# Three more units per batch of the first softmax turned by device memory and VectorE, straight into SBUF

## The diff under test

Units 1 to 6 of the first softmax go by device memory, in both batches. They land alternately in `xn` and in the second half of `f32s`. VectorE turns unit s-3 at the start of step s into a new tile in SBUF, `pt_raw`, one instruction of 128x1024, ahead of the maximum of unit s; ScalarE makes the high part at the start of step s; VectorE the low part right behind the maximum. `pt_raw` lies where `pt_lo` lies, so the subtraction is in place.

```diff
-DMA_CAM = ((2, 4, 6), (2, 4, 6))
+DMA_CAM = (1, 2, 3, 4, 5, 6)
...
+        with raw_pt:
+            pt_raw = sb("pt_raw", [P, 2, T, 2 * P], scope=raw_pt)
+        pt_lo = sb("pt_lo", [P, 2, T, 2 * P], F32R)
...
-                return 2 if t[0] == "p" and t[2] < T else t[2] % 2
+                return 2 - DMA_CAM.index(t[2]) % 2 if t[0] == "p" and t[2] < T else t[2] % 2
...
@@ ScalarE
+            def cam_high(b, u):
+
+                wait(act, camt_ready, b, cam_by(u))
+                A(unit_of(pt_hi, u), unit_of(pt_raw, u), ACT.Copy).then_inc(camhi_ready, 1)
...
                 for s in range(UNITS + 2):
+                    if s - 3 in DMA_CAM:
+                        cam_high(b, s - 3)
...
-                    if s - 3 < T and by_dma(b, s - 3):
-                        prob_high(b, s - 3)
@@ VectorE
+            def cam_turn(b, u):
+
+                d, count = back("p", b, u)
+                dve.wait_ge(probs_back[d], count)
+                if u >= 4:
+                    wait(dve, ctx_psum, b, (u - 4) // 2 + 1)
+                V.transpose(unit_of(pt_raw, u).rearrange("p t (i c) -> p i t c", i=Q),
+                            landing(d).rearrange("p (i t r) -> p i t r", i=Q, t=T)).then_inc(camt_ready, 1)
+
+            def cam_low(b, u):
+
+                wait(dve, camhi_ready, b, cam_by(u))
+                V.tensor_tensor(unit_of(pt_lo, u), unit_of(pt_raw, u), f(unit_of(pt_hi, u)), ALU.subtract)\
+                    .then_inc(camlo_ready, 1)
...
                 for s in range(UNITS + 2):
+                    if s - 3 in DMA_CAM:
+                        cam_turn(b, s - 3)
                     if s < UNITS - 1:
                         row_max(b, s)
+                    if s - 3 in DMA_CAM:
+                        cam_low(b, s - 3)
...
-                    if s - 3 < T and by_dma(b, s - 3):
-                        turn_probs(b, s - 3)
-                        prob_low(b, s - 3)
@@ TensorE, cam_context
-                wait(pe, ptlo_ready, b, 4 * p + 4)
+                for u in (2 * p, 2 * p + 1):
+                    if u in DMA_CAM:
+                        wait(pe, camlo_ready, b, cam_by(u))
+                    else:
+                        wait(pe, ptlo_ready, b, turned_by(u))
```

More of the change, by code:

```diff
@@ L27 @@
 TOGETHER = ((T, T + 1), (T + 2, T + 3), (T + 4,), (T + 5,))
-DMA_CAM = ((2, 4, 6), (2, 4, 6))
-TRIPS = ([("p", 0, u) for u in (*DMA_CAM[0], *DMA_UNITS)] + [("h", 0, 3), ("h", 1, 0), ("h", 1, 1)]
-         + [("p", 1, u) for u in (*DMA_CAM[1], *DMA_UNITS)] + [("h", 1, 3)])
+DMA_CAM = (1, 2, 3, 4, 5, 6)
+TRIPS = ([("p", 0, u) for u in (*DMA_CAM, *DMA_UNITS)] + [("h", 0, 3), ("h", 1, 0), ("h", 1, 1)]
+         + [("p", 1, u) for u in (*DMA_CAM, *DMA_UNITS)] + [("h", 1, 3)])
 C_CT, C_BQ, C_BK, C_BVC, C_BV, C_GATE, C_B1, C_W0, C_W1 = 0, 4, 6, 8, 9, 11, 12, 20, 21
@@ L41, in adaln_block_kernel @@
     ctx = ExitStack()
-    raw, raw_w1, raw_w2 = ExitStack(), ExitStack(), ExitStack()
+    raw, raw_w1, raw_w2, raw_pt = ExitStack(), ExitStack(), ExitStack(), ExitStack()
     with ctx:
@@ L110, in adaln_block_kernel @@
             wmod2_raw = sb("wmod2_raw", [P, EC, 4 * E], scope=raw)
-        pt_hi, pt_lo = (sb(f"pt_{n}", [P, 2, T, 2 * P], F32R) for n in ("hi", "lo"))
+        pt_hi = sb("pt_hi", [P, 2, T, 2 * P], F32R)
+        with raw_pt:
+            pt_raw = sb("pt_raw", [P, 2, T, 2 * P], scope=raw_pt)
+        pt_lo = sb("pt_lo", [P, 2, T, 2 * P], F32R)
         gt_hi, gt_lo = (a[:, :, :, :].rearrange("p a t n -> p (a t n)")
@@ L176, in adaln_block_kernel @@
         pnorm_ready = lsem("pnorm_ready", T)
-        t_psum = lsem("t_psum", 2 * UNITS - 2)
+        t_psum = lsem("t_psum", 2 * (UNITS - len(DMA_CAM)) - 2)
         apart_psum = lsem("apart_psum", 2)
-        pthi_ready = lsem("pthi_ready", 2 * UNITS)
-        ptlo_ready = lsem("ptlo_ready", 2 * UNITS)
+        pthi_ready = lsem("pthi_ready", 2 * (UNITS - len(DMA_CAM)))
+        ptlo_ready = lsem("ptlo_ready", 2 * (UNITS - len(DMA_CAM)))
+        camt_ready = lsem("camt_ready", len(DMA_CAM))
+        camhi_ready = lsem("camhi_ready", len(DMA_CAM))
+        camlo_ready = lsem("camlo_ready", len(DMA_CAM))
         ctx_psum = lsem("ctx_psum", T // 2)
@@ L246, in adaln_block_kernel, with turned_by, psum_by, cam_by @@
                       "wvp": wv_lo_ready, "gate": gate_copied, "row": row_added}
[L248 to L261, removed]
+        IN_BANKS = [u for u in range(UNITS) if u not in DMA_CAM]
+        def turned_by(u, g=1):
+            return 2 * IN_BANKS.index(u) + g + 1
+        def psum_by(u, g=1):
+            return 2 * [v for v in IN_BANKS if v != APART].index(u) + g + 1
+        def cam_by(u):
+            return DMA_CAM.index(u) + 1
+        def unit_of(a, u):
+            return a[:, (u // 2) % 2, :, (u % 2) * P:(u % 2 + 1) * P]
         T_JOBS = []
@@ L267, in adaln_block_kernel @@
                 T_JOBS += [(0, "mod", 1)]
-            T_JOBS += [(b, "p", 2 * u + g) for u in turn_order(b) if u != APART for g in range(2)] + [(b, "h", r) for r in range(4, 8)]
+            T_JOBS += [(b, "p", 2 * u + g) for u in IN_BANKS if u != APART for g in range(2)] + [(b, "h", r) for r in range(4, 8)]
         T_READ_OUT = {"p": ptlo_ready}
@@ L295, in read_out @@
                 s = qklo_ready
-            return s, b * per.get(s, 0) + (turned_by(b, k // 2, k % 2) if kind == "p" else k + 1)
+            return s, b * per.get(s, 0) + (turned_by(k // 2, k % 2) if kind == "p" else k + 1)
         def v_bank(b, t):
@@ L410, in send_probs, with landing_free @@
                 write_rows(TRIPS.index(("p", b, u)), prob[:, u % 3, :])
+            def landing_free(trip):
+                before = slot(trip)[1]
+                if before is None:
+                    return
+                kind, b, n = before
+                if kind == "h":
+                    wait(sp, ht_psum, b, 2 * n + 2)
+                elif n < T:
+                    wait(sp, camt_ready, b, cam_by(n))
+                else:
+                    wait(sp, t_psum, b, psum_by(n))
             def fetch_probs(b, u):
-                if by_dma(b, u - 2) and u not in (T, T + 1):
-                    wait(sp, t_psum, b, psum_by(b, u - 2))
-                elif u >= T:
+                landing_free(("p", b, u))
+                if u == T:
                     wait(sp, qklo_ready, b, 8)
-                elif b == 0:
+                if b == 0 and u == DMA_CAM[0]:
                     wait(sp, ht_psum, 0, 4)
@@ L426, in send_norm @@
                 write_rows(k, xn[:, :, :].rearrange("p t e -> p (t e)"))
[L427 to L431, removed]
+                landing_free(TRIPS[k])
                 read_rows(k)
             for b in range(B):
-                for units in (*((u,) for u in DMA_CAM[b]), *TOGETHER):
+                for units in (*((u,) for u in DMA_CAM), *TOGETHER):
                     for u in units:
@@ L693, in prob_high @@
                     else:
-                        wait(act, t_psum, b, psum_by(b, u, g))
+                        wait(act, t_psum, b, psum_by(u, g))
                     if b == 0 and u == 0:
@@ L708, in softmax_exp @@
                 elif u >= 3:
-                    wait(act, t_psum, b, psum_by(b, u - 3))
+                    wait(act, t_psum, b, psum_by(u - 3))
                 dst, src = prob[:, u % 3, :], s_ps[u % 2][:, :]
@@ L769, in _ @@
                 for s in range(UNITS + 2):
+                    if s - 3 in DMA_CAM:
+                        cam_high(b, s - 3)
                     if s - 2 in DMA_UNITS and s < UNITS - 1:
                         softmax_exp(b, s)
-                    if s >= 2 and not (s - 2 < T and by_dma(b, s - 2)):
+                    if s >= 2 and s - 2 not in DMA_CAM:
                         prob_high(b, s - 2)
@@ L944, in turn_norm @@
                 turn(("h", b, n), "h", (2 * n, 2 * n + 1), ht_psum)
+            def cam_turn(b, u):
[9 more added lines that the diff above has]
+                    .then_inc(camlo_ready, 1)
             def prob_low(b, u):
                 for g in range(2):
-                    wait(dve, pthi_ready, b, turned_by(b, u, g))
+                    wait(dve, pthi_ready, b, turned_by(u, g))
                     dst = (slice(None), (u // 2) % 2, slice(4 * g, 4 * g + 4), slice((u % 2) * P, (u % 2 + 1) * P))
@@ L1377, in attend @@
                 u = T + i
-                wait(pe, ptlo_ready, b, 2 * u + 2)
+                wait(pe, ptlo_ready, b, turned_by(u))
                 a_free(b, "pv", i)
```

## The program it belongs to

```python
h = _layernorm(x) * (1 + ca) + sa
base_A   = softmax(einsum('bsd,btd->bst', Q_cam, K_cam) * SCALE)        # 128 of 256 features
cam_ctx  = einsum('bst,btd->bsd', base_A, V_cam)
cam_bias = einsum('bsd,btd->bst', tanh(cam_ctx * cam_gate), K_cam) * (SCALE * layer_weight)
final_attn = softmax(attn_scores + cam_bias)
x = x + ga * (final_attn @ V @ c_proj_w + c_proj_b)
h = _layernorm(x) * (1 + cb) + sb
x = x + gb * (gelu(h @ proj1.T + proj1_bias) @ proj2.T + proj2_bias)
```

## Where the time went without the edit

| what | before |
|---|---|
| median of 3 runs | 300.14 us |
| the profiled execution, its span in the trace | 298.67 us, 296.8 us |
| TensorE busy (matmul) | 291.6 us, 98%, 1720 instructions |
| VectorE busy | 220.3 us, 74%, 431 |
| ScalarE busy | 161.6 us, 54%, 272 |
| GpSimd busy | 142.7 us, 48%, 185 |
| granted clock | 0.999 |
| maximum of a unit, `nmax` L956 | x32, 1215 ns |
| low part out of PSUM, `pt_lo` L950, 128x512 | x60, 683 ns |
| a subtraction out of SBUF, L987, 128x512 | x32, 766 ns |
| read back into `xn`, issue to landing | 3.2 us, median |

### Profiler output for the unedited kernel

One profiled execution on the slowest core, in us unless ns is written; L12 is line 12 of the kernel. 1 busy time (PEld: TensorE's weight loads), 2 busy tenths in 40 slices (PEclk: granted clock), 3 DMA queues, 4 the chain that ended last, 5 costly groups with the idle time before them and its releaser, 6 DMA issues.

```text
span 296.8 us, 4825 instructions
## 1 busy us (share of the span) xinstructions
PE 291.6 (98%) x1720; PEld 258.6 (87%) x1720; DVE 220.3 (74%) x431; ACT 161.6 (54%) x272; POOL 142.7 (48%) x185
## 2 busy tenths in 40 slices
PE   8999999999999999999999999999999999999995
PEld 7898988999988998888888888889998999888885
DVE  4796768787689989778975687697768995946632
ACT  2665766763443448616933686656443445924920
POOL 3435837497776548049033141564263145325523
PEclk9999999999999999999999999999999999999999
DMA  6991163358654000461231023346676200041002
GB/s 210 376 375 33 33 181 103 110 161 255 171 196 141 2 1 2 128 192 35 73 107 35 3 70 116 99 135 157 205 222 188 88 0 4 21 122 53 18 0 73
DMA packets 23864, 33.36 MB, mean 112 GB/s; under 512 B 2464, under 2 KB 19616, under 8 KB 23840
## 3 DMA queue, kind: packets, MB, share of 16 engines
q1 hardware_dynamic: 23840, 33.05, 36.7%
HBM read 18.89 MB, written 13.63 MB: 110 GB/s over the span
## 4 chain that ended last, share of the span: by engine, by line
PE 66%; DVE 14%; ACT 6%; DMA 5%; issue 4%; POOL 2%; SPq 2%; DVEq 0%; ACTq 0%; POOLq 0%
PE a_ps L1411 9%; PE s_ps L210 8%; PE s_ps L212 7%; PE s_ps L211 7%; PE a_ps L210 7%; PE a_ps L212 7%; PE a_ps L211 6%; DVE nmax L956 5%; DMA f32s<-turned 4%; PE a_ps L1410 4%; ACT prob L713 4%; DVE pt_lo L950 3%; DVE t_ps L934 2%; SPq L397 2%; PE s_ps L1188 2%
## 5 line engine op out<-in xcount | busy, mean ns | idle before, releaser
L713 ACT ACTIVATE prob<-s_ps,nmax 128x1024 f32<-128x1024 f32 x32 | 35.7, 1117 | 48.8 <-DVE nmax L956 46.9
L956 DVE TENSOR_REDUCE nmax<-s_ps 128x1 f32<-128x1024 f32 x32 | 38.9, 1215 | 5.9 <-PE s_ps L212 5.9
L698 ACT ACTIVATE pt_hi<-t_ps 128x512 fp32r<-128x512 f32 x60 | 33.8, 598 | 16.3 <-DVE t_ps L934 10.1
L1411 PE MATMUL a_ps<-w_two,pt_hi 128*128 128x512 f32 x120 | 41.7, 396 | 0.0
L950 DVE TENSOR_TENSOR pt_lo<-t_ps,pt_hi 128x512 fp32r<-128x512 f32 x60 | 38.5, 683 | 2.6 <-ACT pt_hi L698 2.0
L210 PE MATMUL s_ps<-k_hi,q_hi 128*128 128x512 f32 x96 | 37.8, 394 | 0.0
L212 PE MATMUL s_ps<-k_hi,q_lo 128*128 128x512 f32 x96 | 37.5, 391 | 0.0
L211 PE MATMUL s_ps<-k_lo,q_hi 128*128 128x512 f32 x96 | 37.5, 391 | 0.0
L210 PE MATMUL a_ps<-v_hi,pt_hi 128*128 128x256 f32 x128 | 36.4, 285 | 0.6 <-DVE pt_lo L950 0.5
L212 PE MATMUL a_ps<-v_hi,pt_lo 128*128 128x256 f32 x128 | 35.8, 280 | 0.0
L211 PE MATMUL a_ps<-v_lo,pt_hi 128*128 128x256 f32 x128 | 35.7, 279 | 0.0
(11 more groups left out here) (179 smaller groups left out, 750.6 us busy)
## 6 DMA issues: line engine op xcount, KB each, us to landing
turned<-prob SPq DMA_DIRECT2D x72, 128.0 KB, 2.4
f32s<-turned SPq DMA_DIRECT2D x16, 512.0 KB, 3.7
xn<-turned SPq DMA_DIRECT2D x6, 512.0 KB, 3.2
w_raw<-w_t SPq DMA_DIRECT2D x2, 1024.0 KB, 12.2
turned<-xn SPq DMA_DIRECT2D x16, 128.0 KB, 2.4
out<-x_all SPq DMA_DIRECT2D x16, 128.0 KB, 1.7
x_all<-x SPq DMA_DIRECT2D x3, 512.0 KB, 9.5
wmod_raw<-wmod SPq DMA_DIRECT2D x1, 1024.0 KB, 8.9
```

The costliest lines, as they stand in the source:

```text
L698: A(pt_hi[:, (u // 2) % 2, 4 * g:4 * g + 4, (u % 2) * P:(u % 2 + 1) * P], p_bank(b, u, g)[:, :].rearrange("p (t n) -> p t n", n=P), ACT.Co ...
L713: A(dst, src, ACT.Exp, bias=nmax[:, u:u + 1], accum_out=rsum[:, u:u + 1]).then_inc(exp_ready, 1)
L956: V.tensor_reduce(nmax[:, u:u + 1], s_ps[u % 2][:, :], AX.X, ALU.max, negate=True).then_inc(nmax_ready, 1)
L1411: last = M(o[:, :].rearrange("p (v n) -> p v n", v=2), gt_hi[:, c, n], w2_two[:, :, c, :], start=c == 0, stop=c == HC - 1)
```

## Timing with the edit

Run time went up by 6.2%.

The kernel takes 319.3 us (median of 4 runs, 316.85 to 320.52) against 300.48 us of the kernel before, timed beside it. The ratio is 1.0625, with a 95% interval of 1.0543 to 1.0706. The profiled execution took 320.52 us, its span in the trace is 318.9 us (296.8 before). The spans lie 22.1 us apart and the medians 18.8, as the profiled execution of before, with 298.67 us, was quicker than its median and that of the change slower than its own.

What follows compares the result with a forecast made beforehand. The prediction took TensorE as the bound where the change acts, with VectorE coming to bind and eating the gain; 0.5 us lost in the first batch and 1.5 in the second gave 300.1 + 2 = 302 us, range 297.5 to 305.5.

Steps and rivals of the forecast that it cites:

- The gain, TensorE sheds up to 4.7 or 5.2 us: On TensorE, three more units per batch lose their transposes: at most 4.7 us less work, 5.2 by the chain of waits.
- VectorE's prices: For units 1, 3 and 5, a 1.28 us subtraction becomes a turn of about 1.3 us plus a subtraction of about 1.5.
- the right victim: Second batch, projection at 183.07: TensorE 1.6 us earlier, V tile 7's low part 0.4 later or more, 0.5 to spare.
- 0.6 had been forecast: Second batch, context product at 192.20: unit 3's low part would come about 192.8, 0.6 us later than before.
- the sum: Whole kernel: about 0.5 us lost in the first batch and 1.5 in the second, 300.1 + 2 = 302 us.
- its 1 us for a late landing: Second batch: unit 1 lands about 179.3, some 1 us after VectorE could turn it (178.3).
- So I expect about 0.5 us lost in the first batch and 1.5 in the second: Both batches: the net loss expected after the gain is eaten and the trip adds its delay, giving 302 us.
- "6.9 us" for a trip: Unit 1, second batch: from division at 172.36 through writes, waiting, read issue and 3.2 us landing takes 6.9 us.
- "about 4 us each" for SyncE: In the rival, SyncE's trips run serially at about 4 us each.
- The rival: Turns of units 1 and 2 wait 2 us or more in both batches: 306 us; slower by over 1% got 0.35.

## Looking back

### Why the prediction was wrong

The prediction was 302.0 us (297.5 to 305.5), most likely no change; the kernel took 319.3 us, 6.3% more than before. The main cause: six trips through device memory per batch, one after the other on SyncE's queue, stand in VectorE's order ahead of the maximum that starts a step. Without these trips, VectorE's work and order unchanged, the kernel took 303.7 us; with the trips made but not waited for, 311.6 us. So 15.6 of the 19 us belong to the trips, 7.8 of them to VectorE's wait for landings and 7.9 to the making of the trips, most of it because SyncE came 5.5 us late to the first unit of the first batch's final softmax, and some 2.4 us because ScalarE, which refills a unit's buffer, waited for its writes. This split holds for taking the wait away first, since in the first batch the two prices overlap. The other 3.2 us are the price of VectorE's new order, less what the transposes gave back.

- **The gain, TensorE sheds up to 4.7 or 5.2 us: right as work, worthless here.** The transposes of six units went (1720 to 1672 matmuls), but TensorE then stood idle for 18.5 us more.
- **VectorE's prices: nearly right.** The turn was put at about 1.3 us and took 1.245, the subtraction at about 1.5 and took 1.226. (The 1.5 was two times 766 ns, a mean that a few slow ones raise; the median of these 32 subtractions was 690 ns.) The prediction also named the right victim: the V tile's low part behind the maximum, and the projection that needs its bank. With the trips left out TensorE waited 1.62 and 1.60 us there; the prediction's own numbers (TensorE 1.6 us earlier, the low part 0.4 later, 0.5 to spare) give 1.5. At the context product it waited 1.2 us in each batch, where 0.6 had been forecast, and about 1 us in each batch for unit 8's low part, which was in no term. So the sum without its 1 us for a late landing comes to about 301 us, and with the trips left out the kernel took 303.7. With units 2, 4 and 6 alone sent, but turned ahead of the maximum, it took 303.9 us, and there too unit 8 came late: VectorE waited 3.24 us for it where it had waited 1.29.
- **"So I expect about 0.5 us lost in the first batch and 1.5 in the second": the step that failed.** It holds 1 us of waiting for a landing, for unit 1 in the second batch alone. VectorE waited 11.6 us: 5.21, 0.83 and 0.89 us for units 1, 5 and 6 in the first batch, and 1.30, 2.41 and 0.93 in the second. For the first batch no wait was counted. There unit 1 was divided by 33.03 us, but SyncE is in order too and first issued four other transfers (`gates`, which the first softmax does not use); the writes began at 36.80, VectorE waited 5.21 us and TensorE 6.9. The kernel before writes its first unit behind the same transfers; only there it was unit 2, wanted a step later. The trace of before shows this in SyncE's timeline, and the sum left it out:

```profile
34.74 2.44 SPq L393 DMA_DIRECT2D gates<-h  x4
37.23 2.05 SPq L397 DMA_DIRECT2D turned<-prob  x4
```

Had the writes begun at 33.03 us, some 1.4 of the 5.21 us would be left (an estimate from these rows; those four transfers set behind the writes were not tried). That is near the second batch, where the writes of unit 1 began at 183.93, right behind its division, and VectorE waited 1.30 us. The prediction's "some 1 us" for that wait came near by luck: counted from the division, the landing came 1.1 us later than it said, but VectorE was also free 0.8 us later than its 178.3, since the low part of Q, which ended at 179.25 in the trace of before, stands ahead of the turn. The first softmax, from the maximum of unit 0 to that of unit 9, grew by 8.8 us in the first batch and by 6.6 in the second.

- **"6.9 us" for a trip and "about 4 us each" for SyncE: too small.** The trip took 7.9 and 8.0 us from the first write to the turn: 4.1 and 4.3 us to the issue of the read (3.7 in the trip that the sum went by) and 3.7 to 3.8 to the landing (3.2). The units followed each other at 5.2 us. Which other traffic slowed the transfers was not tried. The sum put a delay on unit 1 alone, but at this pace SyncE falls behind: with the trips left out, the maxima of units 7, 8 and 9 in the second batch came 3.7 us apart. So in the second batch units 5 and 6, divided by 202.24 and 208.65 us, were written only from 204.30 and 209.62, behind the trips ahead of them, and waited for. Overlapping the first three trips brought nothing (318.5 us): unit 5 was no longer waited for, but unit 1 longer, and unit 4 could not be written before its division, which a late turn makes late by way of the maximum and the exponential. Setting all turns one step later freed the V tile (10.2 to 1.4 us of waits), but the context product needs units 1, 3 and 5 in that very step, and the kernel took 330.5 us.
- **The final softmax and the clock were in no term.** What follows the first softmax grew by 3.1 and 3.9 us; TensorE waited there 2.75 and 3.21 us for the low part of unit 8, the first of the final softmax, where it had not before. And after the holes of 6.9 and 3.0 us TensorE's products ran at the lower of its two levels (granted clock 0.50 from 48 to 51 us, which is 1.2 GHz; 0.42 us from start to start instead of 0.23). That cost about 8.8 us in all, an estimate: TensorE was busy 3.6 us longer although the transposes, 5.2 us, were gone.
- **The rival** (the units come closer together than SyncE's trips, so that turns of units 1 and 2 wait 2 us or more in both batches, 306 us) had the right side and less than a third of the size. Its mechanism showed, but at units 5 and 6; unit 2 was waited for in neither batch, and unit 1 of the first batch was late because of the four transfers ahead of it.

Behind the last write's issue at 38.41 us came 2.43 us until it was complete, and 3.79 us for the read, so of the first trip's 7.9 us only 1.6 lay in the issue of the other three writes: a faster issue could not have made the trip short. The Trainium skill, "DMA: Bandwidth & Descriptors", section "Anatomy of one DMA — SWDGE (gpsimd) path", says of transfers that GpSimd issues that each carries a nearly constant cost of about 2 us, most of it the confirmation of the last byte, heaviest for device memory. The writes here are issued by SyncE, and their 2.43 us are near that figure.

The granted clock was 0.77 from 45 to 48 us, within the 6.9 us hole, 0.50 from 48 to 51, where the products began again, 0.59 from 51 to 54, with TensorE busy throughout, and 1.00 from 54 on. By the Trainium skill, "TensorE: Matmul & The Clock Gate", section "What's actually happening", the array is throttled by default and activity releases it. The trace agrees: with these figures the clock fell in and behind the hole and rose again behind the products.

### What to carry to other kernels

When a transfer's consumer is put ahead of a step's first instruction on an in-order engine, count the whole loop from that instruction to the landing (here maximum, exponential, division, then writes and a read in series) against the steps that lie between, and see from both ends whether a step is left: the landing on one side, the product that needs the data on the other. Look up in the trace what the issuing queue does just before the first transfer; a unit that is sent one step earlier may meet a queue that isn't free. Work taken from the bounding engine is worth nothing if it comes back as holes, and a long hole can cost more than its length: behind the holes of 6.9 and 3.0 us the products ran at the lower clock, while with the trips left out, and no hole over 1.7 us, the mean granted clock stayed at 0.998.

### What the runs showed of the hardware

The transposing instruction of VectorE took 1.245 us for 128x1024 from SBUF to SBUF, and the subtraction of such a tile within SBUF 1.226 us. That is a little less than two 128x512 subtractions back to back, which took 1.28 us out of PSUM and 1.29 out of SBUF. The mean of 766 ns for the latter kind hides a median of 690 ns and a few that took up to 1.24 us. Such a slow one was also seen among the long subtractions: 2.31 us in the kernel that sends units 2, 4 and 6 alone. GpSimd was at work on a weight at the same time (from 65.04 to 67.90 us), and one of its instructions there took 1.60 us where the median was 0.62; whether the two slowed each other was not tried.
